# Depthwise 13x13 convolution: one matmul per channel for all thirteen tap rows, with the steps added afterwards

**Profile.** One profiled execution on the slowest core, in us unless ns is written; L12 is line 12 of the kernel. 1 busy time (PEld: TensorE's weight loads), 2 busy tenths in 40 slices (PEclk: granted clock), 3 DMA queues, 4 the chain that ended last, 5 costly groups with the idle time before them and its releaser, 6 DMA issues. The chain is left out here.

```text
span 387.3 us, 7136 instructions; the slowest of 8 cores (383.9 to 387.3 us)
## 1 busy us (share of the span) xinstructions
PE 346.1 (89%) x2887; PEld 161.5 (42%) x2887; DVE 303.3 (78%) x554; ACT 204.5 (53%) x251; POOL 46.8 (12%) x81
## 2 busy tenths in 40 slices
PE   6998999999999799998998999999986899978993
PEld 2555433333333353564554333333332333335683
DVE  4666899999991548787678999999912499998882
ACT  2362678777778324402444777767874369630321
POOL 6970000000000000175000000000000300000000
PEclk8999899999999999999999999999999699998997
DMA  7198000000001010000692000000000898920001
GB/s 191 44 235 183 0 3 3 1 3 3 3 2 49 0 42 3 0 0 3 157 230 49 1 3 3 1 3 2 2 4 2 96 128 107 133 26 0 2 3 42
DMA packets 42824, 17.04 MB, mean 44 GB/s; under 512 B 38344, under 2 KB 40040, under 8 KB 42792
## 3 DMA queue, kind: packets, MB, share of 16 engines
q1 hardware_dynamic: 42456, 16.32, 24.0%
q10 hardware_dynamic: 336, 0.27, 0.2%
HBM read 6.96 MB, written 0.68 MB: 20 GB/s over the span
## 5 line engine op out<-in xcount | busy, mean ns | idle before, releaser
L470 DVE TENSOR_REDUCE l_maxima<-l_banks 128x1 f32<-128x512 f32 x256 | 162.0, 680 | 14.8 <-PE l_banks L303 13.3
L445 ACT ACTIVATE l_probs<-l_scores 128x1024 f32<-128x1024 f32 x128 | 127.2, 1026 | 45.6 <-PE l_scores L327 45.4
L339 PE MATMUL l_banks<-l_probs,v_ext_sb 128*32 128x256 f32 x1024 | 81.4, 391 | 0.6 <-ACT l_weighed L439 0.3
L327 PE MATMUL l_scores<-q_swapped_sb,k_swapped_sb 64*128 64x512 f32 x138 | 55.0, 462 | 4.2 <-DMA q_swapped_sb<-l_shift 2.8
L303 PE MATMUL l_banks<-k_stack_sb,q_stack_sb 64*128 64x512 f32 x128 | 50.4, 456 | 0.7 <-DVE k_stack_sb L464 0.7
L303 PE MATMUL l_banks<-k_swapped_sb,q_swapped_sb 64*128 64x512 f32 x128 | 50.8, 462 | 0.1
L327 PE MATMUL l_scores<-q_stack_sb,k_stack_sb 64*128 64x512 f32 x118 | 47.4, 459 | 2.4 <-ACT l_probs L445 2.0
L339 PEld LDWEIGHTS l_banks<-l_probs,v_ext_sb 128*32 128x32 f32 x1024 | 20.5, 108 | 42.1 <-ACT l_probs L445 23.8
L327 PEld LDWEIGHTS l_scores<-q_swapped_sb,k_swapped_sb 64*128 64x128 f32 x138 | 22.2, 188 | 30.6 <-issue 21.9
L557 POOL TENSOR_TENSOR two_heads_sb<-l_turned,l_inv 128x96 f32<-128x96 f32 x16 | 5.6, 348 | 212.8 <-DVE l_inv L503 212.8
L327 PEld LDWEIGHTS l_scores<-q_stack_sb,k_stack_sb 64*128 64x128 f32 x118 | 18.6, 184 | 30.4 <-issue 15.6
(11 more groups left out here) (259 smaller groups left out, 442.3 us busy)
## 6 DMA issues: line engine op xcount, KB each, us to landing
toeplitz_sb<-taps_rows SPq DMA_DIRECT2D x4, 1152.0 KB, 21.4
q_swapped_sb<-q_stack_sb SPq DMA_DIRECT2D x16, 256.0 KB, 5.5
k_swapped_sb<-k_stack_sb SPq DMA_DIRECT2D x16, 256.0 KB, 6.0
w_conv_sb<-conv SPq DMA_DIRECT2D x1, 432.0 KB, 6.6
x_quads_sb<-xhat_sb SPq DMA_DIRECT2D x4, 96.0 KB
out<-x_sb SPq DMA_DIRECT2D x2, 192.0 KB, 2.1
w_sb<-w SPq DMA_DIRECT2D x2, 144.0 KB, 4.6
proj_sb<-proj SPq DMA_DIRECT2D x16, 18.0 KB
```

The source lines that it names most:

```text
L327: ins = pe.matmul(scores[u % 2][:, i, :], rows(1, h)[:, c * P:(c + 1) * P], rows(0, h)[:, half(i)], start=True, stop=True)
L339: ins = pe.matmul(pv[32 * j:32 * j + 32, 0:QUARTER], v_ext[:, c, h, :], probs[:, u % PROBS, j * QUARTER:(j + 1) * QUARTER], start=(c == 0) ...
L445: act.activation(probs[:, u % PROBS, :], scores[u % 2][:].rearrange("p i n -> p (i n)"), ACT.Exp).then_inc(S["exp_done"], 1)
L470: ins = dve.tensor_reduce(maxima[:, h % 2, c, i:i + 1], ring[r % RING][:], AX.X, ALU.max)
```

**Timings so far.**

| what | value |
|---|---|
| time, median of 3 runs (lowest to highest) | 388.82 us (387.75 to 390.8) |
| the profiled execution's own time | 390.33 us |
| span of its slowest core (all: 383.9 to 387.3) | 387.3 us |
| granted TensorE clock, mean by core | 0.971 to 0.985 |
| busy share TensorE / VectorE / ScalarE / GpSimd | 89% / 78% / 53% / 12% |
| third and fourth layer | from about 300.8 us on |
| tap matmuls of the fourth layer | 366.2 to 381.4 us |
| DMA of the Toeplitz blocks | 4 transfers of 1152 KB, 21.4 us median to landing |

**Task.**

```python
C, KL, KS = (96, 13, 3)
def _dwconv(x, w, pad):
    return jax.lax.conv_general_dilated(x, w, window_strides=(1, 1), padding=[(pad, pad), (pad, pad)],
                                        feature_group_count=w.shape[0], dimension_numbers=('NCHW', 'OIHW', 'NCHW'))
def _bn(y, g, b, m, v):
    scale = (g / jnp.sqrt(v + EPS))[None, :, None, None]
    shift = (b - m * g / jnp.sqrt(v + EPS))[None, :, None, None]
    return y * scale + shift
...
```

**Patch.** A fourth step takes in the thirteenth tap row; its other three quarters are zero, and GpSimd clears them at the start of the third layer, ahead of its other memsets. For each channel one matmul has all four steps as its weights (128 output columns = 4 steps x 32 pixels) and 35 image rows as its moving operand. The copies out of PSUM put each step's sums, shifted by 4 image rows a step, into one tile of [128, image row, channel]; rows that a step does not reach are cleared. For each image row a matmul with that tile as weights and a matrix of four stacked, reversed identities as moving operand adds the four steps and turns the row back. VectorE adds the result to x from PSUM. The thirteen VectorE operations, the copies of the sums and the 32x32 transposes are gone.

```diff
-TAP_ROWS = KL - 1
-DW_STEPS = TAP_ROWS // 4
+DW_STEPS = -(-KL // 4)
+TAP_ROWS = KL
...
-TURNED_DVE = (0,)
+TURNED_DVE = (1, 3, 5)
+PER_BANK = BANK // DW_ROWS
+
+
+def rows_of_step(s):
+
+    first = REACH // 2 - 4 * s
+    return max(0, first), min(H, first + DW_ROWS)
...
+        batches = [range(c, min(c + PER_BANK, C)) for c in range(0, C, PER_BANK)]
...
+        sums = [psum[-1], psum[0]]
...
+        def step_from(m, s):
+            first, last = rows_of_step(s)
+            at = first + 4 * s - REACH // 2
+            rows = slice(32 * s, 32 * s + 32)
+            return psum[m][rows, 0:len(batches[m]) * DW_ROWS].rearrange("p (c r) -> p c r", r=DW_ROWS)[:, :, at:at + last - first]
+
+        def step_to(m, s):
+            first, last = rows_of_step(s)
+            rows = slice(32 * s, 32 * s + 32)
+            return shifted[rows, first:last, batches[m].start:batches[m].stop].rearrange("p y c -> p c y")
...
         def tensor(pe):
...
-            pe.wait_ge(toeplitz_in, 4 * DMA_INC)
+            pe.wait_ge(*toeplitz_zero)
+            pe.wait_ge(toeplitz_in, KL * DMA_INC)
...
-            for m in range(BATCHES):
-                for cc in range(GROUP):
-                    c = m * GROUP + cc
-                    for s in range(DW_STEPS):
-                        for k in range(BLOCKS):
-                            ins = pe.matmul(batch(m)[32 * k:32 * k + 32, cc, :], toeplitz[:, 32 * k + c, s, :],
-                                            rows_t[:, k, 4 * s:4 * s + H, c], start=(cc == 0 and s == 0),
-                                            stop=(s == DW_STEPS - 1), skip_group_check=True)
+            for m, channels in enumerate(batches):
+                for n, c in enumerate(channels):
+                    ins = pe.matmul(windows(m, n), toeplitz[:, c].rearrange("p s x -> p (s x)"), rows_t[:, c // 32, :, c % 32],
+                                    start=(n == 0), stop=True, skip_group_check=True)
                 ins.then_inc(sums_done, 1)
+
+            keep_clock(pe, warm, sums[0][:], WARM_SHIFTED)
+            pe.wait_ge(shifted_act, 2 * len(batches))
+            pe.wait_ge(shifted_dve, 2 * len(batches))
+            for y in range(H):
+                i, at = divmod(y, H // 2)
+                ins = pe.matmul(sums[i][0:C, at * W:(at + 1) * W], shifted[:, y, :], delta[:, ::-1],
+                                start=True, stop=True, skip_group_check=True)
+                if at == H // 2 - 1:
+                    ins.then_inc(summed, 1)
...
         def vector(dve):
...
-            for dx in range(-REACH, REACH + 1):
...
-                dve.scalar_tensor_tensor(out=to, in0=xhat[:, 3 + REACH:3 + H, max(0, dx):W - max(0, -dx)],
-                                         scalar=last_taps[:, REACH + dx:REACH + dx + 1], in1=to, op0=ALU.mult,
-                                         op1=ALU.add).then_inc(tapped, 1)
...
-                dve.transpose(back[:, y, :].rearrange("p y x -> p (y x)"), sums[:, y, :].rearrange("p y c -> p (y c)")
-                              ).then_inc(back_done, 1)
...
+            for m in range(len(batches)):
+                dve.wait_ge(sums_done, m + 1)
+                for s in (2, 3):
+                    dve.tensor_copy(step_to(m, s), step_from(m, s)).then_inc(shifted_dve, 1)
+            for i in range(HALVES):
+                dve.wait_ge(summed, i + 1)
+                dve.scalar_tensor_tensor(out=x[:, half(i)], in0=sums[i][0:C, :], scalar=shift_t, in1=x[:, half(i)],
                                          op0=ALU.add, op1=ALU.add).then_inc(added, 1)
...
-                act.activation(sums_to(m), batch(m), ACT.Copy).then_inc(copied_act, 1)
+                for s in (0, 1):
+                    act.activation(step_to(m, s), step_from(m, s), ACT.Copy).then_inc(shifted_act, 1)
...
         def load_toeplitz(sp):
             sp.wait_ge(taps_out, DMA_INC)
-            for j in range(4):
-                sp.dma_start(toeplitz[32 * j:32 * j + 32].rearrange("p c s x -> p (c s) x"),
-                             bass.AP(tensor=scratch["taps"].tensor, offset=scratch["taps"].offset + j * TAP_COLS,
-                                     ap=[[1, W], [4 * TAP_COLS, C * DW_STEPS], [1, W]])).then_inc(toeplitz_in, DMA_INC)
+            for dy in range(KL):
+                step, j = divmod(dy, 4)
+                if step == DW_STEPS - 1:
+                    sp.wait_ge(toeplitz_zero, 1)
+                sp.dma_start(toeplitz[32 * j:32 * j + 32, :, step, :],
+                             bass.AP(tensor=scratch["taps"].tensor, offset=scratch["taps"].offset + dy * TAP_COLS,
+                                     ap=[[1, W], [KL * TAP_COLS, C], [1, W]])).then_inc(toeplitz_in, DMA_INC)
...
         def set_states(pool):
 
+            pool.memset(toeplitz[:, :, DW_STEPS - 1, :], 0.0).then_inc(toeplitz_zero, 1)
             pool.memset(mix["xhat"][:], 0.0).then_inc(states_set, 1)
```

More of the change, by code:

```diff
@@ L895 @@
 LEAK = 0.01
+WARM_SHIFTED = 3
 WARM_TURN = 10
@@ L1257 @@
 DW_ROWS = H + 3
-DW_ALL = REACH // 2 + DW_ROWS + 2
 BLOCKS = C // 32
@@ L1261, with depthwise @@
 TURNED = DW_ROWS // ROWS_PER_BANK
-TURNED_DVE = (0,)
-def depthwise(nc, tag, xhat, rows_t, x, mean, rstd, norm, x_ready, set_rows, rows_zero, ident, warm, toeplitz, toeplitz_in, last_taps, shift_t, out, stored, sems):
+TURNED_DVE = (1, 3, 5)
[3 more added lines that the diff above has]
+    return max(0, first), min(H, first + DW_ROWS)
+def depthwise(nc, tag, xhat, rows_t, shifted, x, mean, rstd, norm, x_ready, set_rows, rows_zero, ident, delta, warm,
+              toeplitz, toeplitz_zero, toeplitz_in, shift_t, out, stored, sems):
@@ L1266, in depthwise @@
     with ExitStack() as ctx:
[L1267 to L1271, removed]
         psum = [ctx.enter_context(nc.psum_tensor(f"{tag}_psum{i}", [P, BANK], F32)) for i in range(8)]
[L1273 to L1277, removed]
@@ L1278, in depthwise @@
-        GROUP = 4
-        BATCHES = 32 // GROUP
+        assert TURNED * ROWS_PER_BANK == DW_ROWS and TURNED < len(psum)
+        xhat_ready, turned, taken_dve, taken_act, sums_done, shifted_dve, shifted_act, summed, added = (
+            sems(f"{tag}_{n}") for n in ("xhat_ready", "turned", "taken_dve", "taken_act", "sums_done", "shifted_dve", "shifted_act",
+                                         "summed", "added"))
+        batches = [range(c, min(c + PER_BANK, C)) for c in range(0, C, PER_BANK)]
@@ L1281, in bank_to @@
+        assert len(batches) < len(psum)
+        sums = [psum[-1], psum[0]]
         def bank_to(k):
-            first = REACH // 2 + k * ROWS_PER_BANK
-            return rows_t[:, :, first:first + ROWS_PER_BANK, :]
+            return rows_t[:, :, k * ROWS_PER_BANK:(k + 1) * ROWS_PER_BANK, :]
         def bank_from(k):
             return psum[k][:, 0:ROWS_PER_BANK * C].rearrange("p (r k c) -> p k r c", k=BLOCKS, c=32)
-        def batch(m):
-            return psum[m % len(psum)][0:C, 0:GROUP * H].rearrange("p (c y) -> p c y", c=GROUP)
@@ L1291, in sums_to, with windows @@
-        def sums_to(m):
-            return sums[:].rearrange("p y c -> p c y")[:, m * GROUP:(m + 1) * GROUP, :]
+        def windows(m, n):
+            return psum[m][:, n * DW_ROWS:(n + 1) * DW_ROWS]
+        def step_from(m, s):
[3 more added lines that the diff above has]
+            return psum[m][rows, 0:len(batches[m]) * DW_ROWS].rearrange("p (c r) -> p c r", r=DW_ROWS)[:, :, at:at + last - first]
@@ L1326, in vector @@
                 dve.tensor_copy(bank_to(k), bank_from(k)).then_inc(taken_dve, 1)
-            x_rows = x[:].rearrange("p (y x) -> p y x", x=W)
-            for dx in range(-REACH, REACH + 1):
-                to = x_rows[:, 0:H - REACH, max(0, -dx):W - max(0, dx)]
-                if dx > -REACH:
-                    dve.wait_ge(tapped, dx + REACH)
-                dve.scalar_tensor_tensor(out=to, in0=xhat[:, 3 + REACH:3 + H, max(0, dx):W - max(0, -dx)],
-                                         scalar=last_taps[:, REACH + dx:REACH + dx + 1], in1=to, op0=ALU.mult,
-                                         op1=ALU.add).then_inc(tapped, 1)
-            dve.wait_ge(tapped, KL)
-            dve.wait_ge(copied_act, BATCHES)
-            for i in range(HALVES):
-                y = slice(i * H // 2, (i + 1) * H // 2)
-                dve.transpose(back[:, y, :].rearrange("p y x -> p (y x)"), sums[:, y, :].rearrange("p y c -> p (y c)")
-                              ).then_inc(back_done, 1)
-                dve.wait_ge(back_done, i + 1)
-                dve.scalar_tensor_tensor(out=x_rows[:, y, :], in0=back[:, y, ::-1], scalar=shift_t, in1=x_rows[:, y, :],
+            for m in range(len(batches)):
+                dve.wait_ge(sums_done, m + 1)
+                for s in (2, 3):
+                    dve.tensor_copy(step_to(m, s), step_from(m, s)).then_inc(shifted_dve, 1)
+            for i in range(HALVES):
+                dve.wait_ge(summed, i + 1)
```

(18 more changed lines are left out.)

**Estimate beforehand.** The prediction took the last stage as bound by TensorE, with the weight load deciding after the change; -2.7 - 0.3 + 1.8 + 1.4 = +0.2 us gave 389.3 us, likely 386 to 394 us.

**Effect.** The kernel now needs 12.4% more time.

The changed kernel took 441.17 us (median of 4 runs, 435.69 to 444.67) against 388.28 us for the kernel before on the same chip (387.73 to 390.8). The ratio is 1.1243, 95% interval 1.117 to 1.1317: slower by 12%, some 48 us. Two of its four runs, over 1.5% above the fastest, are left out of the ratio, the profiled one (444.67 us) among them. What is read from that profile holds on every core: the tap matmuls last 41.14 to 41.16 us on all eight, and the cores differ mainly in how long they wait for their last load (4.7 to 22.7 us).

A forecast was written before the change was run, and what follows sets the result against it.

The forecast's parts named there:

- The pace of a record: Last stage on TensorE: 192 tap records at 65 ns, 12.5 us against 15.2 us before, 2.7 us gained.
- The tail: Last matmul to last add: copies 1.1 us, 32 matmuls 3.2, add 0.75; with hand-offs 5.2 us, 1.8 us lost.
- The start: Start of the third layer: GpSimd first clears 3072 elements a partition, 2.8 us; first product about 1.4 us later.
- The 0.3 us for the copies split between two engines: Last stage: splitting the seven copies between two engines saves some 0.3 us more.
- The other side: TensorE: loads don't overlap streaming, 88 ns a record, tail 1.5 us longer, 395 us; chance over 1% slower 0.28.
- Streaming: Last stage, 96 tap matmuls: streaming would take half the time, so the weight load should decide.
- The sum of +0.2 us: Whole path: last stage -2.7, copies -0.3, tail +1.8, start of the third layer +1.4 us.

**Why the prediction was wrong.**

The forecast was 389.3 us, no change worth speaking of; measured were 441.17 us, slower by 12%, some 48 us. The main cause is the pace of the 96 new matmuls, most of all the half clock at which they run. Their 192 records, of 128 weight columns and 35 moving columns each, took 41.15 us on every core where the 576 records before took 15.3 us. With the Toeplitz blocks brought in early, by four DMAs from taps padded to sixteen rows, nothing waited and the kernel still took 419.2 us against 388.9, 30 of the 48 us; on its profiled core the series was longer by 22.1 us and the tail behind it by 9.5. The other 18 us are the late loads.

- **The pace of a record was taken as 65 ns, from the transposes.** It measured 214 ns. I argued that the transposes load 128 columns too and come every 88 ns, and called that an upper bound. It is none for the new matmuls: at the full clock their records took 107.5 ns, read between the extra matmuls of a run that kept the clock up. That alone makes the series 20.6 us and not 12.5. The tap matmuls before would have given nearly that: they took 15.3 us for 576 x 32 = 18,432 weight columns, 0.83 ns each, and the new ones load 192 x 128 = 24,576, at 0.84 ns each. Fewer and larger matmuls saved no load time, and the fourth step, mostly zeros, added a third. Each matmul cut into two of 64 weight columns ran at 55.0 ns a record with neighbours in the same half of the array, and at 35.0 ns with the halves alternating. Why the transposes load 128 columns in 88 ns stays open. The Trainium skill, in "TensorE: Matmul & The Clock Gate", section "LDWEIGHTS (loading the stationary operand)", sets a load at the number of columns divided by 1.2, in ns: by its figure an estimated 107 ns for 128 columns and 53 for 64. The traces at the full clock agree for the whole tap matmuls (107.5 ns) and for halves that do not alternate (55.0 ns); the transposes (88 ns) and the alternating halves (35.0 ns) come in below it.

- **The full clock was taken for granted.** This is the step that failed by most: 41.15 us against 20.6 at the full clock. With the loads early, the clock went from 1.0 to 0.5 within 2.6 to 5.9 us of the first tap matmul, while TensorE ran record after record without a gap, and stayed there through the series and the tail. Streaming three times the columns past the same weights kept it at 1.0 and shortened the series to 35.1 us; 56 matmuls that nobody reads, put in between, kept it too and made the kernel 9 us faster (410.4 us); so did the cut into halves, in either order. TensorE's busy share was 100% in these series with and without the fall, so it does not tell them apart. The Trainium skill, in the section "Part 1: The HAM clock gate (the "warmup" mystery)" of "TensorE: Matmul & The Clock Gate", has a gate with a half and a full state set by how busy the engine has been; the trace shows these two levels, and that a busy share of 100% in the profile did not keep the full one.

- **The tail was taken as 5.2 us.** It took 12.9. The matmuls that add the four steps took 10.46 us and not 3.2: 163 ns a record at half clock, about 77 ns at the full one (5 us), where I had put 50. The two copies took 1.6 us and not 1.1.

- **The loads were not in the sum at all.** I read that the Toeplitz blocks come by DMA and did not ask when. Thirteen loads from rows 3,276 B apart moved 50 GB/s in a stretch in which loads from rows 3,024 B apart moved 120, and the last landed at 386 us, 22.7 us after TensorE was ready on the slowest core (4.7 us on the fastest). Padding the rows in DRAM to 4,032 B, with all else as changed, removed the wait on every core (419.88 us). Neither sixteen loads for four nor another spacing of the destination mattered.

- **The start was right, but the path shows little of it.** GpSimd's clearing was put at 2.8 us and 1.4 us of delay; it took 2.66 us, and the first product came 1.3 us later on every core. By the transposes the changed kernel was 0.4 us behind on average over the cores, which differ by more than that among themselves. The 0.3 us for the copies split between two engines came too: from the first transpose to the last of them 3.7 us instead of 4.0.

- **The other side was named too small, and by half the mechanism.** It had loads that do not overlap with the streaming, at 88 ns a record, and gave 395 us. That the load sets the pace was right. That streaming comes on top was not, for 35 columns: twice the 55.0 ns of a half is 110 ns, hardly more than the 107.5 ns of a whole record, though the halves stream twice as much. Only with 105 columns did it add, to 183 ns a record. With the measured series and tail of the run with early loads, the same sum gives about 420 us, beside the 419.2 measured.

- **Three of the sums were loose, which changed nothing.** Streaming was put at half of before, but 192 x 35 columns are 36% of 576 x 32. The sum of +0.2 us on 388.8 us makes 389.0 us and not 389.3. And 88 ns for the 64 records of the tail is 2.4 us more than the 3.2, not 1.5.

With early loads and alternating halves the kernel took 392.99 us, the series 13.6 us; what then remained was the tail, 11.0 us from the last tap matmul to the end of the last add where it had been 3.4, its clock at half for most of the adding matmuls.

**What to carry to other kernels.**

Count the weight columns that all matmuls load, padding included, beside the moving columns. With few moving columns, fewer and larger matmuls cost the same per weight column (0.83 and 0.84 ns here), and cutting them to alternate between parts of the array can be faster (two records of 64 columns in 70 ns, one of 128 in 107.5). Read the granted clock of the stretch, not the busy share, and price new matmuls like these, 128 columns loaded for 35 streamed, at half the clock too. For a changed DMA, work out when it lands and compare the spacing of its source with a load that is known to be fast.

**What the runs showed of the hardware.**

- TensorE's clock fell from 1.0 to 0.5 with no idle time before it, inside a gapless series of 128-column loads with 35 moving columns; 56 extra matmuls in between kept it at 1.0 and saved 9 us.
- A float32 record with 32 or 35 moving columns took about the same time per weight column at the full clock: 0.83 ns with 32 columns, going round three groups of the array, 0.86 with 64 in one half (55.0 ns), 0.84 with 128 (107.5 ns). Why going round three groups gains nothing by this count, where two alternating halves do, stays open.
- Alternating the column halves of the array took a record of 64 weight columns from 55.0 to 35.0 ns. The Trainium skill, in "TensorE: Matmul & The Clock Gate", section "The mechanism" of Part 3, says of a load that it overlaps with matmuls in flight "only when row_grp differs", and also names a background weight buffer for loads pulled ahead; here all matmuls use all 128 rows, and a change of the column half went with the faster pace. The measurement decides, with one reserve: the faster order also let neighbours read the same image rows.
- The spacing of 128 B pieces in DRAM changed the rate of a load from 50 GB/s (3,276 B) to 90 (4,032 B) and 120 (3,024 B), with compute unchanged. The mechanism is open.
